# A two-tensor join of layer 2's partial sums: on VectorE four slots later, or on GpSimd at the group's end

## The chip, the cores and the metric

One core of a Trainium2 chip. The time is the device time of one execution in microseconds (us). Engines are named as in the profile: PE (TensorE; PEld is its weight load), DVE (VectorE), ACT (ScalarE), POOL (GpSimd) and SP (SyncE, which here issues most of the DMAs).

## The reference

A recommender model for a batch of 512: 39 embedding rows of 16 numbers for each sample, a compressed interaction network of three layers, and a small perceptron on top.

```python
e = jnp.stack([tbl_0[ids[:, 0]], ..., tbl_38[ids[:, 38]]], axis=1)     # 512 x 39 x 16
x0 = xk = e
for W in (f0, f1, f2):
    z = jnp.einsum('bfd,bgd->bfgd', x0, xk).reshape(b, f * g, d)
    xk = jnp.einsum('bpd,pm->bmd', z, W)                               # 512 x 128 x 16
    outs.append(xk)
z = jnp.sum(jnp.concatenate(outs, axis=1), axis=-1)                    # 512 x 384
h = jnp.maximum(jnp.concatenate([z, dense_ctx], axis=1) @ W_top1 + b_top1, 0.0)
h = jnp.maximum(h @ W_top2 + b_top2, 0.0)
y = h @ W_top3
```

## The kernel before

The batch is cut into 4 chunks of 128 samples and each chunk into 4 groups, so there are 16 groups, G0 to G15. A group has 512 columns (sample, d), which are four tiles of 128. Every engine has its own program, written out by hand in a fixed order; semaphores alone tie the engines together.

**Layer 2** is most of the work. For each tile of a group, TensorE multiplies the layer-1 result (split in a high and a low part, so three matmuls: lines 851 to 853) by the weights of four of the 39 fields at a time. Ten such blocks for four tiles make 40 units, which are laid out in 10 slots of four units. The product of each field must then be scaled by the embedding value and summed over the fields. Units of even blocks go to VectorE, which multiplies and adds in one instruction into `xd` (line 722, `fma`). Units of odd blocks go to ScalarE, which scales them into `scaled` (line 512), and GpSimd adds these up (lines 439 to 446, `add`) into `xp`. The slots 0 to 4 are the first pair of tiles (p = 0), the slots 5 to 9 the second (p = 1). Units go through four PSUM banks, two for VectorE (`tt` = 0, 1) and two for ScalarE, and TensorE waits for a bank to come free before it starts the next unit in it.

**The join** `join_x2(G)` adds a group's `xp` to its `xd`: 128x512 numbers, both operands in SBUF. VectorE makes it in slot 3 of the next group, behind the `fma` and the pair products of that slot. It counts `x2_ready` up, for which TensorE's layer 3 (`layer3_g`, line 864) waits, two slots or more later. The last group has a join of its own, in two halves (`join_last`).

**Layer 1 of the next group** runs between: VectorE forms pair products in PSUM (`form_pairs`, line 680), ScalarE keeps a rounded copy (line 481), VectorE the rest (line 688), and TensorE multiplies (lines 829 to 834). Before a group's first pair product ScalarE copies the group's `base` rows into PSUM; for group G + 2 it does that in slot 8 of group G (`keep_base`, line 487), ahead of that slot's scaling, and waits there for the DMA of `base`.

**GpSimd** also issues the embedding gathers (line 413, one per table and chunk): those of the chunks 2 and 3, 39 each, stand between its additions, five for each pair of tiles, from G2's second half on; chunk 2's last gather is in the first half of G6, chunk 3's in the first half of G10. SP waits for all of a chunk's gathers, then stores them in eight DMAs to DRAM in laps (lines 270 and 271), and only then loads `base` (lines 319 and 320) and the rest for the group after next from there.

The additions of a pair of tiles: step 0 needs the first two scaled blocks, each further step up to 3 one more, and the steps 4 and 5 fold the sum to 128 columns and write `xp`. ScalarE may write a block of `scaled` again when `pool_added` says that the pair before is through with it; the latest of these is the block of slots 3 and 8, which waits for step 5 of the pair before.

Of the kernel before, what the change touches and what calls it, by code (L numbers as in the profile page):

```python
# [9 lines left out]
ALU = mybir.AluOpType  # L10
# [6 lines left out]
GPC = 4  # L17
GROUPS = CHUNKS * GPC
# [23 lines left out]
FMAS = TPG * VOFF[-1]  # L42
SKEWED = (0, 1, 8, 9)
SCALED = TPG * BLOCKS // 2
ADDS = PAIRS * 2 * (BLOCKS // 2 + 1)
# [57 lines left out]
def fma_order(s):  # L103


    n = NF[2 * (s % 5)]
    if s in SKEWED:
        return [(0, 0)] + [x for i in range(n - 1) for x in ((i + 1, 0), (i, 1))] + [(n - 1, 1)]
    return [(i, tt) for i in range(n) for tt in range(2)]
# [17 lines left out]
def gather_plan():  # L127


    plan = {}  # L130
    for c in range(1, CHUNKS):
        todo = [(c, f) for f in range(F)]
        if c == 1:
            del todo[:EARLY]
            phases = range(0, 5)
        else:
            first = 2 * GPC * (c - 2) + 5
            phases = range(first, first + 2 * GPC)
        n = -(-len(todo) // len(phases))
        for i, x in enumerate(todo):  # L140
            plan.setdefault((phases[i // n], i % n), []).append(x)
    return plan


def build(nc, ids, tables, w0a_d, w0b_d, f1, f2, wt1_d, wtd_d, wt2_d, bt2_d, wt3_d, dense_t, rank_d, small_d, small_ids,
# [10 lines left out]
    with ctx:  # L156
        def sb(name, shape, dt=F32):
            return ctx.enter_context(nc.sbuf_tensor(name, shape, dt))

        def sem(name):  # L160
            return ctx.enter_context(nc.semaphore(name))
# [25 lines left out]
        xd = sb("xd", [P, GPC, TPG, M])  # L187
        xp = sb("xp", [P, 2, TPG, M])
# [67 lines left out]
        fma_done = sem("fma_done")  # L256
        act_scaled = sem("act_scaled")
        last_added = sem("last_added")
        pool_added = sem("pool_added")
        x2_ready = sem("x2_ready")  # L260
# [139 lines left out]
        @block.gpsimd  # L400
        def _(pool):
            nc.gpsimd.memset(ident[:], 0.0).then_inc(ident_zero, 1)
            pool.wait_ge(ident_zero, 1)
            nc.gpsimd.affine_select(out=ident[:], in_=ident[:], compare_op=ALU.not_equal, fill=1.0, base=0,
                                    pattern=[[-1, P]], channel_multiplier=1).then_inc(ident_ok, 1)

            def gather(c, f):

                if c >= 2 and f == 0:
                    for n in range(GPC):  # L410
                        pool.wait_ge(et_stored[n], 32 * (c - 1))
                    pool.wait_ge(ep_ready, c - 1)
                nc.gpsimd.indirect_dma_start(  # L413
                    out=e_next[:, c % 2, f, :], out_offset=None, in_=tables[f],
                    in_offset=bass.IndirectOffsetOnAxis(ap=idx_all[:, c, f:f + 1], axis=0)).then_inc(gathered[c % 2], 16)

            pool.wait_ge(ids_in, 16)
            for f in others:
                gather(0, f)

            pool.wait_ge(w1h_ok, 2)
            nc.gpsimd.tensor_tensor(w1l[:, W1_CUT:], w1_raw[:, W1_CUT:], w1h[:, W1_CUT:].bitcast(F32),
                                    ALU.subtract).then_inc(w1l_ok, 1)
            for f in range(EARLY):
                gather(1, f)

            def add(G, p, step, tt, alone=False):

                n = 12 * p + 2 * step + tt
                if alone:  # L430
                    n = 12 * p + 6 + step - 3 + 1
                if step < 4:

                    pool.wait_ge(act_scaled, SCALED * G + 10 * p + 2 * (step + 1) + tt + 1)
                if step > 0:
                    pool.wait_ge(pool_added, ADDS * G + n - 1)
                s = [scaled[:, 2 * ja + tt, :] for ja in range(5)]
                if step < 3:
                    nc.gpsimd.tensor_tensor(s[step + 1], s[step], s[step + 1], ALU.add).then_inc(pool_added, 1)  # L439
                elif step == 3:  # L440
                    nc.gpsimd.tensor_tensor(s[3], s[3], s[4], ALU.add).then_inc(pool_added, 1)  # L441
                elif step == 4:
                    nc.gpsimd.tensor_tensor(s[3][:, 0:2 * M], s[3][:, 0:2 * M], s[3][:, 2 * M:4 * M],  # L443
                                            ALU.add).then_inc(pool_added, 1)
                else:
                    nc.gpsimd.tensor_tensor(xp[:, G % 2, 2 * p + tt, :], s[3][:, 0:M], s[3][:, M:2 * M],
                                            ALU.add).then_inc(pool_added, 1)

            plan = gather_plan()
            for G in range(GROUPS):  # L450
                for p in range(PAIRS):
                    for step in range(6):
                        alone = G == GROUPS - 1 and p == 1 and step >= 3
                        if step == 5 and p == 0 and G >= 2:
                            pool.wait_ge(x2_ready, G - 1)
                        add(G, p, step, 0, alone and step > 3)
                        if not alone:
                            add(G, p, step, 1)
                        for c, f in plan.get((PAIRS * G + p, step), []):
                            gather(c, f)  # L460


        @block.scalar
# [129 lines left out]
        def _(dve):  # L593
# [112 lines left out]
            def fma(G, s, i, tt):  # L706

                p, j = s // 5, 2 * (s % 5)
                tile, f = 2 * p + tt, FOFF[j] + i
                if i == 0:  # L710
                    dve.wait_ge(y_ready, UNITS * G + 4 * s + tt + 1)
                e_col = e_bd[:, G // GPC % 2, TPG * (G % GPC) + tile, f:f + 1]
                y = l2_ps[:, tt, i * M:(i + 1) * M]
                acc = xd[:, G % GPC, tile, :]
                if f == 0:
                    if G >= GPC:
                        dve.wait_ge(g_done, TPG * (G - GPC) + tile + 1)
                    nc.vector.tensor_scalar(acc, y, e_col, None, ALU.mult).then_inc(fma_done, 1)
                else:
                    before = fma_count(s, i - 1, tt) if i else fma_count(s - 1, NF[j - 2] - 1, tt)  # L720
                    dve.wait_ge(fma_done, FMAS * G + before)
                    nc.vector.scalar_tensor_tensor(out=acc, in0=y, scalar=e_col, in1=acc, op0=ALU.mult,  # L722
                                                   op1=ALU.add).then_inc(fma_done, 1)
# [6 lines left out]
                nc.vector.tensor_tensor(xd[:, n % GPC, 2 * p:2 * p + 2], xd[:, n % GPC, 2 * p:2 * p + 2],  # L730
                                        xp[:, n % 2, 2 * p:2 * p + 2], ALU.add).then_inc(x2_ready, 1)

            def join_x2(G):

                dve.wait_ge(fma_done, FMAS * (G + 1))
                dve.wait_ge(pool_added, ADDS * (G + 1))
                nc.vector.tensor_tensor(xd[:, G % GPC], xd[:, G % GPC], xp[:, G % 2], ALU.add).then_inc(x2_ready, 1)  # L737

            def relu_h1(c, bank):
                dve.wait_ge(h1_done, c + 1)  # L740
                nc.vector.tensor_scalar(h1s[:], bank[:], 0.0, None, ALU.max).then_inc(h1_ready, 1)
# [30 lines left out]
            for G in range(GROUPS):  # L772
                c, gi = G // GPC, G % GPC
                ahead = G + 1 < GROUPS
                if gi == 0:
                    dve.wait_ge(e_in, 16 * (c + 1))
                for s in range(SLOTS):
                    L = SLOTS * gi + s
                    for i, tt in fma_order(s):
                        fma(G, s, i, tt)  # L780
                    if ahead and 1 <= s <= KT:
                        keep_pair_lo(G + 1, s - 1)
                    if ahead and s < KT:
                        if G > 0 or s > 0:
                            dve.wait_ge(pair_lo, KT * G + s)
                        form_pairs(G + 1, s)
                    if ahead and s == KT + 1:
                        keep_x1_lo(G + 1)
                    if ahead and s == KT + 2:
                        sum_z1(G + 1)  # L790
                    if s == 3 and G > 0:
                        join_x2(G - 1)
                    if not ahead and s == SLOTS - 2:
                        join_last(0)
                    if c > 0 and L == RELU1_AT:
                        relu_h1(c - 1, l3_ps)
                    if c > 0 and L == RELU2_AT:
                        relu_h2(c - 1)
                    if c > 0 and L == Y_AT:
                        keep_y(c - 1)  # L800
# [271 lines left out]
```

## Time and profile before

| | |
|---|---|
| median of 3 runs | 692.49 us (692.31 to 694.32) |
| the profiled execution's own time | 695.78 us |
| its span in the trace | 694.0 us |
| mean granted TensorE clock | 0.97 |
| PE / DVE / POOL / ACT busy | 92% / 81% / 78% / 70% |
| GpSimd, slice by slice (tenths) | 6878999949989997979889997976577666757540 |

The span has a prologue (to 56.55 us, where the first layer-2 matmul starts), 16 groups of 32 to 42 us, and a tail of some 25 us behind the last group. A busy share is a mean over all of it. The line of tenths cuts the span into 40 slices of 17.4 us; GpSimd is near full up to the middle, while there are gathers, and at six or seven tenths behind.

### The profile page before, as it was taken

What the parts mean: (1) busy time and instruction counts of PE and PEld (TensorE: products, weight loads), DVE (VectorE), ACT (ScalarE), POOL (GpSimd) and SP (SyncE); (2) the same over time, 40 slices, a digit from 0 to 9 for tenths busy, and PEclk for the clock granted to TensorE, in tenths of its full rate; (3) what the DMA queues carried; (4) which work ended last, traced back from release to release, by engine and by line L of the source; (5) the groups of instructions that cost most, each with busy time, mean ns of one, the idle gap of its engine ahead of it and who ended that gap; (6) DMA issues with size and microseconds to landing.
All of it is one profiled execution on the core that took longest, in us unless ns stands there. A gap on an engine that the chain in (4) does not pass through costs nothing.

```text
span 694.0 us, 11242 instructions
## 1 busy us (share of the span) xinstructions
PE 641.9 (92%) x2951; PEld 514.2 (74%) x2951; DVE 563.6 (81%) x1541; ACT 484.1 (70%) x1530; POOL 538.0 (78%) x523
## 2 busy tenths in 40 slices
PE   5539999969999999999999999999999999999977
PEld 5316877757777878887777878887777888887757
DVE  3937999989889798898789898899789898987440
ACT  3505888749887776768887776768887776767750
POOL 6878999949989997979889997976577666757540
PEclk9759999989999999999999999999999999999978
DMA  8297832143221231035311231035311221000000
GB/s 272 43 203 202 274 83 80 23 127 85 73 66 65 69 91 52 13 48 160 100 53 64 75 86 54 11 51 157 95 54 61 76 80 58 3 2 0 1 2 0
DMA packets 70931, 53.93 MB, mean 78 GB/s; under 512 B 55201, under 2 KB 57361, under 8 KB 70530
## 3 DMA queue, kind: packets, MB, share of 16 engines
q1 hardware_dynamic: 58482, 51.07, 25.3%
q0 software_dynamic: 4320, 1.11, 1.7%
q10 hardware_dynamic: 8064, 1.02, 1.1%
q8 instruction: 23, 0.38, 0.2%
q14 instruction: 42, 0.34, 0.2%
HBM read 49.90 MB, written 3.28 MB: 77 GB/s over the span
## 4 chain that ended last, share of the span: by engine, by line
PE 74%; DVE 16%; issue 5%; DMA 3%; ACT 1%; SPq 1%; DVEq 0%
PE l_ps L851 18%; PE l_ps L853 17%; PE l_ps L852 17%; DVE xd L722 9%; PE l_ps L864 5%; PE l_ps L872 5%; PE l_ps L829 2%; PE l_ps L830 2%; PE l_ps L831 2%; DVE xd L737 2%; DVE pl L688 2%; PE l_ps L956 1%; DMA w<-in_small 1%; PE l_ps L905 1%; PE l_ps L944 1%
## 5 line engine op out<-in xcount | busy, mean ns | idle before, releaser
L512 ACT ACTIVATE scaled<-l_ps,e_bd 128x128 f32<-128x128 f32 x1280 | 347.6, 384 | 98.4 <-PE l_ps L853 95.7
L722 DVE SCALAR_TENSOR_TENSOR xd<-l_ps,e_bd,xd 128x128 f32<-128x128 f32 x1152 | 330.5, 343 | 67.2 <-PE l_ps L853 62.4
L439 POOL TENSOR_TENSOR scaled<-scaled 128x512 f32<-128x512 f32 x192 | 246.1, 1305 | 89.2 <-ACT scaled L512 88.6
L851 PE MATMUL l_ps<-w1h,x1h 128*128 128x512 f32 (+1 forms) x640 | 281.0, 439 | 16.0 <-DVE xd L722 14.5
L853 PE MATMUL l_ps<-w1h,x1l 128*128 128x512 f32 (+1 forms) x640 | 249.9, 390 | 0.0
L852 PE MATMUL l_ps<-w1l,x1h 128*128 128x512 f32 (+1 forms) x640 | 249.8, 390 | 0.0
L851 PEld LDWEIGHTS l_ps<-w1h,x1h 128*128 128x128 f32 x640 | 121.1, 189 | 55.5 <-DVE xd L722 25.0
L413 POOL DMA_INDIRECT e_next<-in_tbl,idx_all x135 | 134.0, 993 | 28.2 <-issue 15.2
L853 PEld LDWEIGHTS l_ps<-w1h,x1l 128*128 128x128 f32 x640 | 120.6, 188 | 26.0
L852 PEld LDWEIGHTS l_ps<-w1l,x1h 128*128 128x128 f32 x640 | 121.4, 190 | 20.5
L441 POOL TENSOR_TENSOR scaled<-scaled 128x512 f32<-128x512 f32 x63 | 79.8, 1291 | 11.4 <-ACT scaled L512 10.8
L481 ACT CAST ph<-pair_ps 128x512 fp32r<-128x512 f32 (+1 forms) x105 | 67.0, 638 | 20.4 <-DVE pair_ps L680 19.8
L680 DVE TENSOR_TENSOR pair_ps<-base_ps,shifted 128x512 f32<-128x512 f32 (+1 forms) x105 | 73.2, 698 | 3.1
L872 PEld LDWEIGHTS l_ps<-gs,w 128*128 128x128 f32 x312 | 54.8, 198 | 10.0
L522 ACT COPY gs<-l_ps 128x320 f32<-128x320 f32 x62 | 47.2, 762 | 21.0 <-PE l_ps L864 21.0
L688 DVE TENSOR_TENSOR pl<-pair_ps,ph 128x512 fp32r<-128x512 f32 x90 | 61.0, 678 | 0.0
L872 PE MATMUL l_ps<-gs,w 128*128 128x128 f32 x312 | 55.6, 282 | 0.0
L864 PE MATMUL l_ps<-eblk,xd 128*128 128x320 f32 x124 | 45.3, 449 | 4.4 <-DVE xd L730 3.4
L443 POOL TENSOR_TENSOR scaled<-scaled 128x256 f32<-128x256 f32 x63 | 46.1, 757 | 0.4
L829 PE MATMUL l_ps<-ph,w0h 128*128 128x512 f32 x90 | 36.7, 408 | 0.0
L831 PE MATMUL l_ps<-ph,w0l 128*128 128x512 f32 x90 | 35.7, 397 | 0.0
L830 PE MATMUL l_ps<-pl,w0h 128*128 128x512 f32 x90 | 35.6, 396 | 0.0
(80 smaller groups left out, 410.9 us busy)
## 6 DMA issues: line engine op xcount, KB each, us to landing
shifted<-et_dram SPq DMA_DIRECT2D x48, 468.0 KB
base<-et_dram SPq DMA_DIRECT2D x16, 234.0 KB
base<-et_dram SPq DMA_DIRECT2D x92, 40.0 KB
shifted<-et_dram SPq DMA_DIRECT2D x92, 40.0 KB
gs<-in_f SPq DMA_DIRECT2D x1, 2496.0 KB, 15.2
w<-in_f SPq DMA_DIRECT2D x1, 2496.0 KB, 9.3
e_next<-in_tbl,idx_all POOLq DMA_INDIRECT x135
shifted<-et_dram SPq DMA_DIRECT2D x48, 44.0 KB
```

Of the source, the lines that this page charges most:

```text
L413: nc.gpsimd.indirect_dma_start(out=e_next[:, c % 2, f, :], out_offset=None, in_=tables[f], in_offset=bass.IndirectOffsetOnAxis(ap=idx_all[ ...
L439: nc.gpsimd.tensor_tensor(s[step + 1], s[step], s[step + 1], ALU.add).then_inc(pool_added, 1)
L441: nc.gpsimd.tensor_tensor(s[3], s[3], s[4], ALU.add).then_inc(pool_added, 1)
L512: last = nc.scalar.activation(scaled[:, 2 * ja + tt, i * M:(i + 1) * M], l2_ps[:, 2 + tt, i * M:(i + 1) * M], ACT.Copy, scale=e[:, FOFF[j] ...
L680: nc.vector.tensor_tensor(pair_ps[0:r, :], base_ps[0:r, :], shifted[0:r, t, :], ALU.mult).then_inc(pairs_ok, 1)
L688: nc.vector.tensor_tensor(to[0:r, n % 2, :], pair_ps[0:r, :], ph[0:r, n % 2, :].bitcast(F32), ALU.subtract).then_inc(pair_lo, 1)
L722: nc.vector.scalar_tensor_tensor(out=acc, in0=y, scalar=e_col, in1=acc, op0=ALU.mult, op1=ALU.add).then_inc(fma_done, 1)
L851: nc.tensor.matmul(y, xh, w1h[:, rows], start=True, stop=False)
L852: nc.tensor.matmul(y, xh, w1l[:, rows], start=False, stop=False)
L853: nc.tensor.matmul(y, xl, w1h[:, rows], start=False, stop=True).then_inc(y_ready, 1)
L864: nc.tensor.matmul(bank[:, 0:SB8 * FG], xd[:, q // TPG, q % TPG, :], eblk[:, q, :], start=True, stop=True).then_inc(g_done, 1)
L872: mm = nc.tensor.matmul(l3_ps[:, 0:P], w2[:, f, :], gs[:, f, :], start=(f == 0), stop=(f == F - 1))
```

## The change

The join of G0 to G14 is written in GpSimd's program, behind step 5 of the group's second pair, instead of in VectorE's, slot 3 of the next group. The operation, its operands and the two semaphores that it waits for are the same, and so is the semaphore that it counts up. The join of the last group stays on VectorE.

```diff
+            def join_x2(G):
+
+                pool.wait_ge(fma_done, FMAS * (G + 1))
+                pool.wait_ge(pool_added, ADDS * (G + 1))
+                nc.gpsimd.tensor_tensor(xd[:, G % GPC], xd[:, G % GPC], xp[:, G % 2], ALU.add).then_inc(x2_ready, 1)
+
             plan = gather_plan()
             for G in range(GROUPS):
                 for p in range(PAIRS):
@@
                         for c, f in plan.get((PAIRS * G + p, step), []):
                             gather(c, f)
+                if G + 1 < GROUPS:
+                    join_x2(G)
@@
-            def join_x2(G):
-
-                dve.wait_ge(fma_done, FMAS * (G + 1))
-                dve.wait_ge(pool_added, ADDS * (G + 1))
-                nc.vector.tensor_tensor(xd[:, G % GPC], xd[:, G % GPC], xp[:, G % 2], ALU.add).then_inc(x2_ready, 1)
-
@@
-                    if s == 3 and G > 0:
-                        join_x2(G - 1)
```

VectorE's program before, from the end of slot 1 to slot 4 of G1 (l_ps is `l2_ps`; line 737 is the join):

```order
L688 TENSOR_TENSOR pl<-pair_ps,ph 128x512
L680 TENSOR_TENSOR pair_ps<-base_ps,shifted 128x512
L722 SCALAR_TENSOR_TENSOR xd<-l_ps,e_bd,xd 128x128 x8
L688 TENSOR_TENSOR pl<-pair_ps,ph 128x512
L680 TENSOR_TENSOR pair_ps<-base_ps,shifted 128x512
L737 TENSOR_TENSOR xd<-xd,xp 128x512
L722 SCALAR_TENSOR_TENSOR xd<-l_ps,e_bd,xd 128x128 x8
L688 TENSOR_TENSOR pl<-pair_ps,ph 128x512
```

In the changed program the row of line 737 is gone, and the eight `fma` of slot 4 follow the pair product at once; nothing else of VectorE moves.

GpSimd's changed program, from the end of G5 to the fold of G6's first pair (the number behind `in_tbl` is the table; 38 is the last of chunk 2; line 453 is the join):

```order
L413 DMA e_next<-in_tbl_34,idx_all 128x16
L446 TENSOR_TENSOR xp<-scaled 128x128 x2
L453 TENSOR_TENSOR xd<-xd,xp 128x512
L439 TENSOR_TENSOR scaled<-scaled 128x512 x2
L413 DMA e_next<-in_tbl_35,idx_all 128x16
L439 TENSOR_TENSOR scaled<-scaled 128x512 x2
L413 DMA e_next<-in_tbl_36,idx_all 128x16
L439 TENSOR_TENSOR scaled<-scaled 128x512 x2
L413 DMA e_next<-in_tbl_37,idx_all 128x16
L441 TENSOR_TENSOR scaled<-scaled 128x512 x2
L413 DMA e_next<-in_tbl_38,idx_all 128x16
```

The join now stands ahead of all additions and gathers of the next group; in the program before, the same rows stand there without line 453.

## Rows read from the trace of the kernel before

**Rows 1.** Waits of PE: engine, line <- releaser: us in total, times, longest.

```profile
PE l_ps L851 <- DVE xd L722: 14.5, 9, 6.6
```

**Rows 2.** Windows: one group each, G0, G1, G2, G4, G5, G6, G12, G13, G14.

```profile
core 0: us, PE busy (x) PEld busy (x) DVE busy (x) ACT busy (x) POOL busy (x), PEclk, DMA share, GB/s
56.55:88.79 32.24, 32.24 (x139) 25.44 (x140) 30.59 (x91) 25.50 (x86) 28.82 (x28) 1.00 0.72 229
88.79:122.17 33.38, 32.47 (x141) 25.40 (x140) 32.32 (x94) 26.77 (x92) 31.99 (x33) 1.00 0.29 82
122.17:163.69 41.52, 34.92 (x141) 27.24 (x140) 38.30 (x94) 27.11 (x90) 30.63 (x30) 0.92 0.29 70
...
202.88:239.91 37.03, 35.84 (x161) 28.45 (x160) 33.26 (x95) 29.42 (x96) 35.30 (x35) 1.00 0.22 66
239.91:279.89 39.98, 38.67 (x203) 32.78 (x201) 34.69 (x94) 26.77 (x91) 34.95 (x36) 1.00 0.27 70
279.89:318.92 39.03, 38.42 (x196) 31.78 (x195) 34.71 (x94) 28.06 (x93) 33.60 (x34) 1.00 0.29 66
...
514.58:551.21 36.63, 35.84 (x161) 28.45 (x160) 32.85 (x95) 29.41 (x96) 25.90 (x25) 1.00 0.20 64
551.21:589.75 38.54, 38.54 (x203) 32.77 (x201) 33.26 (x94) 26.77 (x91) 25.18 (x24) 1.00 0.25 70
589.75:627.93 38.18, 38.18 (x196) 31.70 (x195) 33.27 (x94) 26.35 (x91) 25.22 (x24) 1.00 0.01 2
```

**Rows 3.** One line, the join: duration in ns, least/median/most, and first and last start.

```profile
L737 DVE TENSOR_TENSOR xd<-xd,xp x15: 681/1532/7135, 102.7 to 641.3; 128x512 f32<-128x512 f32 x15
```

**Rows 4.** Timeline of DVE, then of POOL, in G2: start, us.

```profile
136.12 7.13 DVE L737 TENSOR_TENSOR xd<-xd,xp 128x512 f32<-128x512 f32 x1
...
135.19 4.99 POOL L439 TENSOR_TENSOR scaled<-scaled 128x512 f32<-128x512 f32 x4
140.15 2.47 POOL L441 TENSOR_TENSOR scaled<-scaled 128x512 f32<-128x512 f32 x2
```

**Rows 5.** Lines by shape: busy us, mean ns, idle before.

```profile
L439 POOL TENSOR_TENSOR scaled<-scaled 128x512 f32<-128x512 f32 x192 | 246.1, 1305 | 89.2 <-ACT scaled L512 88.6
```

**Rows 6.** Timeline of POOL in G6: gathers of chunk 2, the second the last.

```profile
297.85 1.24 POOL L413 DMA_INDIRECT e_next<-in_tbl,idx_all  x1 [0.16 <-POOL scaled L439]
...
301.85 0.95 POOL L413 DMA_INDIRECT e_next<-in_tbl,idx_all  x1
```

**Rows 7.** Waits of POOL, 97.4 to 302.8 us, then 302.8 to 458.6 us.

```profile
POOL scaled L439 <- ACT scaled L512: 15.0, 7, 10.0
...
POOL scaled L439 <- ACT scaled L512: 10.5, 8, 3.7
```

**Rows 8.** Timeline of SP in G6: the first store of laps, the loads of `base`.

```profile
304.21 0.33 SPq L270 DMA_DIRECT2D et_dram<-e_next  x1
...
309.02 0.84 SPq L319 DMA_DIRECT2D base<-et_dram  x1
309.90 0.52 SPq L320 DMA_DIRECT2D base<-et_dram  x1
```

**Rows 9.** DMA issues by line: count, KB each, median us to landing.

```profile
eblk<-e_dram SPq DMA_DIRECT2D x32, 40.0 KB, 2.2
...
e_bd<-e_dram SPq DMA_DIRECT2D x3, 320.0 KB, 3.6
```

**Rows 10.** Timeline of ACT in G6, slot 8, then of PE, slot 9's third unit.

```profile
314.44 0.60 ACT L487 COPY base_ps<-base 128x512 f32<-128x512 f32 x1
314.96 2.18 ACT L512 ACTIVATE scaled<-l_ps,e_bd 128x128 f32<-128x128 f32 x8
...
317.45 0.39 PE L851 MATMUL l_ps<-w1h,x1h 128*128 128x512 f32 x1
```

**Rows 11.** Timeline of POOL and ACT in G4: G3's last step 5, slot 3's scaling.

```profile
210.93 0.89 POOL L446 TENSOR_TENSOR xp<-scaled 128x128 f32<-128x128 f32 x2
...
215.07 2.17 ACT L512 ACTIVATE scaled<-l_ps,e_bd 128x128 f32<-128x128 f32 x8 [0.83 <-PE l_ps L853]
```

## The prediction

> **What bounds the kernel now.** I begin with who TensorE waits for. Its only waits for VectorE behind the first layer-2 matmul and ahead of the tail are nine of line 851 for line 722, 14.5 us in all, the longest 6.6 [rows 1]. To see where they lie I read one window for each group [rows 2]. In G13 and G14 PE busy equals the length of the window: TensorE sets the time alone there. In G1, G2, G4, G5, G6 and G12 the length is more than PE busy, by 0.91, 6.60, 1.19, 1.31, 0.61 and 0.79 us. The windows of G8, G9 and G10 repeat those of G4, G5 and G6 to 0.1 us and are not shown; G3, G7 and G11 have their length within 0.2 us of PE busy.
>
> Then I look for what VectorE does ahead of these waits. The join of line 737 takes 681 ns at the least, 1532 at the median and 7135 at the most, for one and the same shape [rows 3]. The longest shows why: it starts at 136.12 in G2 and ends at 143.25, and GpSimd adds without a pause from 135.19 to 142.62 [rows 4]. I read it so: the join, with both inputs in SBUF, gets through when GpSimd stands still, and is held up while GpSimd adds. Behind it stand the eight `fma` of slot 4, which free the banks that TensorE waits for. So the join is paid twice on VectorE, with its own 0.7 us and with GpSimd's additions.
>
> **The change part by part.** *What is removed.* The cost of a join is the length of its group less that of a group with the same matmuls and no stall. G0 does what G1 and G2 do: 33.38 - 32.24 = 1.14 and 41.52 - 32.24 = 9.28. In G2 the granted clock is 0.92 against 1.00 in all other windows, so that 6.60 us of idle time and some 2.7 us of slower matmuls behind it make the 9.28. G4 and G12 have one PE busy, 35.84: 37.03 - 35.84 = 1.19 and 36.63 - 35.84 = 0.79. G5 against G13: 39.98 - 38.54 = 1.44. G6 against G14: 39.03 - 38.18 = 0.85 [rows 2]. G8, G9 and G10 again cost 1.19 + 1.44 + 0.85 = 3.48. The sum is 1.14 + 9.28 + 3.48 + 3.48 + 0.79 = **18.2 us**, of which 13.9 lie ahead of slot 8 of G6, 3.5 between there and slot 8 of G10, and 0.8 behind.
>
> *What is added.* One addition of 128x512 on GpSimd, of which 192 took 1305 ns each [rows 5]. It waits for the addition right ahead of it; the gather that stands behind an addition pays 0.16 us for that. VectorE's last `fma` of the group is long done, so that wait is free. Against this, VectorE's join no longer holds GpSimd up: the gather that met it took 1.24 us, another 0.95 [rows 6]. So a join costs GpSimd between 1.25 - 0.29 = 1.0 (the pace of the four in [rows 4], no pause) and 1.31 + 0.16 = 1.47 us (nothing given back); I take 1.31 + 0.16 - 0.29 = **1.2**, since both rows are of this same place. In G11 to G14 it is hidden: GpSimd is busy for 25 to 26 of 37 us.
>
> *Where it is not hidden.* With ten gathers a group, GpSimd is busy for 35.3 of 37.0 us in G4 [rows 2], and the change shortens the group to 35.8 while it adds 1.2. GpSimd falls behind. The last gather of a chunk has a listener on the critical engine: SP stores and reloads what it fetched, and ScalarE takes `base` in slot 8 of G6 and of G10, ahead of that slot's scaling, on which TensorE waits. In G6 the last gather ends at 302.80 [rows 6], SP's first store follows at 304.21 and the loads of `base` at 309.02 and 309.90 [rows 8]. Their landing has no row; loads of SP of 40 and 320 KB took 2.2 and 3.6 us [rows 9], so these of 234 and 22 KB are in by 309.90 + 2.2 = 312.1 to 309.02 + 3.6 = 312.6. ScalarE comes for them at 314.44 [rows 10]: 1.8 to 2.3 us of slack, and I take 2.2. Behind that, half of the scaling from 314.96 is done at 316.05, and TensorE needs it at 317.45 [rows 10]: 1.4 more. So GpSimd may come **3.6 us** late against TensorE at this gather for nothing.
>
> How late does it come? From G1's first addition at 97.4 to 302.8 it waited for ScalarE for 15.0 us [rows 7]. If it waits no more, and carries the six joins of G0 to G5, its last gather is 15.0 - 6 x 1.2 = 7.8 us earlier than before. TensorE could be 13.9 earlier. The lateness is 6.1, less 3.6 leaves a stall of **2.5 us** in slot 8 of G6. This stall gives GpSimd its lead back, and its next waits (10.5 us up to the last gather of G10, the longest 3.7 [rows 7]) come for the most part in G6 and G7, before it is late again. I count 2.7 of them as still to be used up, about a quarter, in G9. Three joins, 3.6, less 2.7 make it 0.9 later, and TensorE is 3.5 faster: 4.4 late against 3.6, a stall of **0.8 us** in G10. In G2 the single gather of chunk 1 stands behind the first step of the first pair, early enough.
>
> GpSimd's additions have a second listener, ScalarE's scaling of slots 3 and 8, which waits for step 5 of the pair before. In G4 step 5 ends at 211.82 and the scaling starts at 215.07 [rows 11]: 3.2 us. By then GpSimd can be 3 x 1.2 + 1.14 + 9.28 - 10.0 = 4.0 late, less what shorter waits give in G3 (5.0 us of the 15.0 are such, spread up to G6). I count nothing and keep 0.8 for the range.
>
> *Sum.* 18.2 - 2.5 - 0.8 = 14.9 us. Of the profiled execution's 695.8 us that leaves 680.9. The median of the runs stands 3.3 below that execution, and I take the saving as the same: 692.5 - 14.9 = **677.6 us**.
>
> If c is the cost of a join on GpSimd, the same steps give a saving of 25.7 - 9c: (15.0 - 6c + 3.6) up to G6, (2.7 - 3c + 3.6) up to G10, and 0.8 behind; it can't exceed 18.2. The ends of c give 25.7 - 9.0 = 16.7 and 25.7 - 13.2 = 12.5.
>
> **The rivals.** *The cover holds everywhere.* GpSimd's lateness finds more waits to use up than I count, or ScalarE is not held by `base`. The whole 18.2 us come: 674.3. For it: no row shows ScalarE waiting for GpSimd, and the slack in slot 3 grows where groups are long. Against it: the 15.0 us of waits are all there is ahead of G6.
>
> *GpSimd becomes the bound.* The join costs more than its shape, say 1.9 us, because its wait comes behind two short folds, or the release of slot 3 binds as well. The saving is 25.7 - 17.1 = 8.6: 683.9. For it: GpSimd has no idle slice up to the middle of the span. Against it: 192 additions of this shape took 1.3.
>
> *Slower.* By the same sum the change saves nothing at c = 2.9 us and costs 4 us at 3.3, which gives 696.5: TensorE would then stall in slot 8 of G6 and G10 for more than the joins cost now. Only an addition more than twice as long as those in rows 5 does that.
>
> *The work is simply on the dearer engine.* The same addition takes 1305 ns on GpSimd [rows 5] and 681 on VectorE when nothing holds it [rows 3]. If both were on the path alike, 15 x 0.62 = 9.4 us would be added: 701.9. The Trainium skill ("GPSIMD Engine Reference", section "Engine selection") says just this: an elementwise operation with two inputs belongs on VectorE, GpSimd being about twice as slow. The trace agrees on the ratio for the undisturbed join; but the median join of this kernel takes 1532 ns on VectorE, and it is VectorE's, not GpSimd's, that TensorE is seen to wait for.
>
> *The moved wait goes elsewhere.* VectorE's slot 4 could be held by something else when the join is gone, and nothing changes: 692.5. Against it: G13 and G14, with the same work in slot 4, run at PE busy [rows 2].
>
> **How the numbers follow.** The likeliest is my sum, 677.6, with 0.50, and it takes in joins of 1.0 to 1.47 us (675.8 to 680.0). The full cover has 0.24, the bound on GpSimd 0.20, no change 0.03, slower by either way 0.03. The range has to leave out 2 in 10 at most: below, the full cover's 674.3 less what runs of one kernel differ by (692.3 to 694.3); above, the dearer join's 683.9 and the 0.8 of slot 3. That is 672.5 to 685.0. By 0.3% (2.1 us), which is about what a measurement of this kernel can tell from no change, the first three cases are all faster: 0.94 faster, 0.03 the same, 0.03 slower.
>
> **What would show it.** Right: no wait of line 851 for line 722 longer than a few tenths; G1 and G2 at 32.2 us with a granted clock of 1.00; the join on GpSimd at 1.3 us; GpSimd's additions without waits for ScalarE up to G6; ScalarE waiting 2 to 5 us for `base` in slot 8 of G6, and less or nothing in G10. Wrong: a join on GpSimd over 1.7 us; scalings in slots 3 or 8 that wait for line 446; new stalls of TensorE in G1 to G4, where I count none; or a stall in G6 that is as long as the saving ahead of it, since then the gathers and not the join would be the term that I mis-sized.

## The result and the profile after

| | before | changed |
|---|---|---|
| median | 693.12 us (692.31 to 694.32, 4 runs) | 682.82 us (682.14 to 683.29, 4 runs) |
| profiled execution, own time / span | 695.78 / 694.0 us | 682.58 / 680.8 us |

The ratio is 0.9843, with a 95% interval of 0.9825 to 0.9862: faster by 1.6%, some 10 us. That is inside the range of the forecast (672.5 to 685.0) and near its upper end; 14.9 us were forecast. It is outside the 675.8 to 680.0 that the prediction gave for its own sum.

First who waits for whom. The wait of line 851 for line 722 [rows 1] is gone from TensorE's list. In its place stands one for ScalarE:

```profile
PE l_ps L851 <- ACT scaled L520: 5.5, 2, 4.3
```

The windows of the groups show where. As in [rows 2], each line is one group from TensorE's first matmul to the next group's; here they are G1, G2, G4, G5, G6, G7, G8, G9, G10, G11, G12.

```profile
core 0: us, PE busy (x) PEld busy (x) DVE busy (x) ACT busy (x) POOL busy (x), PEclk, DMA share, GB/s
...
88.10:120.32 32.22, 32.22 (x141) 25.49 (x140) 31.15 (x93) 26.75 (x92) 30.89 (x31) 1.00 0.34 85
120.32:152.81 32.49, 32.44 (x140) 25.57 (x140) 31.33 (x94) 27.12 (x90) 31.49 (x32) 1.00 0.29 58
...
192.00:227.63 35.63, 35.63 (x160) 28.55 (x160) 31.84 (x94) 29.36 (x96) 33.90 (x34) 1.00 0.24 69
227.63:266.04 38.41, 38.41 (x203) 32.70 (x201) 32.10 (x93) 26.74 (x91) 36.54 (x37) 1.00 0.28 73
266.04:309.94 43.90, 39.58 (x197) 32.69 (x195) 33.82 (x97) 28.08 (x93) 39.22 (x39) 0.96 0.23 47
309.94:351.15 41.21, 41.03 (x168) 31.59 (x167) 31.19 (x91) 34.34 (x103) 35.08 (x35) 0.96 0.34 97
351.15:386.79 35.64, 35.64 (x160) 28.55 (x160) 31.83 (x94) 29.34 (x96) 33.76 (x34) 1.00 0.24 69
386.79:425.20 38.41, 38.41 (x203) 32.70 (x201) 32.12 (x93) 26.74 (x91) 36.50 (x37) 1.00 0.26 73
425.20:465.03 39.83, 38.62 (x197) 31.71 (x195) 33.82 (x97) 27.20 (x90) 34.13 (x34) 1.00 0.24 44
465.03:505.12 40.09, 39.87 (x168) 30.18 (x167) 31.07 (x91) 35.25 (x106) 26.03 (x26) 1.00 0.36 105
505.12:540.74 35.62, 35.62 (x160) 28.50 (x160) 31.83 (x94) 29.35 (x96) 26.71 (x26) 1.00 0.21 66
```

G1, G2, G4, G5, G8, G9 and G12 now have the length of their PE busy time, to 0.05 us. Against [rows 2], and 37.05 and 39.91 us for G8 and G9 of the kernel before, they are shorter by 1.16, 9.03, 1.40, 1.57, 1.41, 1.50 and 1.01 us. G6 has become longer, 43.90 us, where G14 does the same work in 38.2, and so have G7 (41.21 for 39.83 before), G10 (39.83 for 39.05) and, by 0.3, G11.

The place in G6 is ScalarE's slot 8, and SP's loads ahead of it. SP's timeline shows the first store, the two loads of `base`:

```profile
296.43 0.33 SPq L270 DMA_DIRECT2D et_dram<-e_next  x1
...
301.25 1.57 SPq L319 DMA_DIRECT2D base<-et_dram  x1
302.86 0.52 SPq L320 DMA_DIRECT2D base<-et_dram  x1
```

ScalarE's timeline shows the copy of `base`, with its wait in brackets, and the scalings that stand behind it:

```profile
305.50 0.59 ACT L495 COPY base_ps<-base 128x512 f32<-128x512 f32 x1 [5.68 <-DMA base<-et_dram]
306.02 2.17 ACT L520 ACTIVATE scaled<-l_ps,e_bd 128x128 f32<-128x128 f32 x8
```

TensorE's timeline shows what waits for them, and how it goes on:

```profile
307.21 0.79 PE L851 MATMUL l_ps<-w1h,x1h 128*128 128x512 f32 x1 [4.33 <-ACT scaled L520]
307.80 0.63 PE L852 MATMUL l_ps<-w1l,x1h 128*128 128x512 f32 x1
```

In [rows 10] this copy waited for nothing. Windows over the stretch behind the wait give the granted clock (the number behind the busy times):

```profile
305.00:307.80 2.80, 0.59 (x1) 0.50 (x2) 0.81 (x3) 2.30 (x9) 0.56 (x1) 0.78 0.73 237
307.80:309.94 2.14, 2.14 (x7) 1.64 (x5) 0.00 (x0) 2.14 (x6) 2.00 (x3) 0.50 0.67 224
309.94:314.68 4.74, 4.74 (x17) 3.79 (x16) 2.61 (x9) 2.37 (x10) 4.55 (x5) 0.63 0.52 155
314.68:318.00 3.32, 3.32 (x17) 2.61 (x16) 2.70 (x9) 2.73 (x11) 3.15 (x5) 1.00 0.25 54
```

After 4.33 us of idle time TensorE runs at 0.50 of its clock, the lower of its two levels, until some 313.4 us (the 0.63 is the mean of a window that ends behind that). So the wait costs G6 5.7 us (43.90 less 38.17) and G7 another 1.4 (41.21 less 39.83).

The page of the profile follows the chain of work that ended last back from the last instruction, step by step to what released it. The engines' shares of that chain have changed hands. Before, then changed:

```profile
PE 74%; DVE 16%; issue 5%; DMA 3%; ACT 1%; SPq 1%; DVEq 0%
```

```profile
POOL 46%; PE 39%; issue 5%; SPq 3%; ACT 3%; DMA 3%; DVE 1%; POOLq 0%; ACTq 0%; DVEq 0%
```

The line of the join stands on GpSimd now:

```profile
L453 POOL TENSOR_TENSOR xd<-xd,xp 128x512 f32<-128x512 f32 x15 | 19.4, 1294 | 2.2
```

The chain leads back through GpSimd's additions and gathers up to the gathers of G6 and G10. The join takes 1294 ns there, with 2.2 / 15 = 0.15 us of idle time ahead of each.

### The profile page after: what moved, and what is told of

The parts are those of the page before. It is cut to its first block, busy times and chain, and to the rows that moved or that the text cites. A ratio compares the mean times of both kernels' runs of the same rounds, so it can differ in the third digit from the quotient of the medians.

```text
span 680.8 us, 11242 instructions
## 1 busy us (share of the span) xinstructions
PE 637.9 (94%) x2951; PEld 511.8 (75%) x2951; DVE 537.3 (79%) x1526; ACT 483.8 (71%) x1530; POOL 555.1 (82%) x538
## 4 chain that ended last, share of the span: by engine, by line
POOL 46%; PE 39%; issue 5%; SPq 3%; ACT 3%; DMA 3%; DVE 1%; POOLq 0%; ACTq 0%; DVEq 0%
POOL scaled L439 17%; POOL e_next L413 16%; PE l_ps L851 9%; PE l_ps L853 9%; PE l_ps L852 9%; POOL scaled L441 6%; PE l_ps L864 4%; POOL scaled L443 3%; PE l_ps L872 3%; ACT scaled L520 2%; POOL xp L446 2%; POOL xd L453 2%; SPq L271 1%; PE l_ps L829 1%; PE l_ps L830 1%
## 5 line engine op out<-in xcount | busy, mean ns | idle before, releaser
L441 POOL TENSOR_TENSOR scaled<-scaled 128x512 f32<-128x512 f32 x63 | 80.1, 1298 | 13.5 <-ACT scaled L520 13.2
L726 DVE TENSOR_SCALAR xd<-l_ps,e_bd 128x128 f32<-128x128 f32 x64 | 22.4, 349 | 19.4 <-PE l_ps L853 19.3
```

## The experiments

The theory: VectorE's join was held up by GpSimd because both its operands lie in SBUF; the change removes that; what it loses again is one wait, ScalarE's for `base` in slot 8 of G6 and G10, behind gathers that GpSimd issues late. The rival: GpSimd as a whole is the bound now, and the wait for `base` only the place where it shows.

**late_base.** ScalarE's copy of `base`, in the groups in which it waits for a new chunk, moves behind the scalings of slot 9.

```diff
-                        if G + 2 < GROUPS:
+                        if G + 2 < GROUPS and gi != 2:
                             keep_base(G + 2)
...
                     scale(G, s, 1)
+                    if G + 2 < GROUPS and gi == 2 and s == SLOTS - 1:
+                        keep_base(G + 2)
```

> The changed kernel, with ScalarE's copy of base in G2, G6 and G10 moved from ahead of slot 8's scalings to behind slot 9's. Theory (what the change loses is ScalarE's wait for base behind the late gathers, with the slower TensorE clock behind it: in G6 and G7 5.7 and 1.4 us, in G10 and G11 1.7 and 0.3): G6 at 38.2 us, G10 at 38.2, time 673 to 676 us. Rival (GpSimd itself is the bound, and the wait for base only the place where it is seen): the loss moves to slots 3 and 8, ScalarE waits there for GpSimd's fold, time 679 to 683.

Measured: 673.65 us (673.12 to 675.25, 5 runs), ratio to the kernel before 0.9716 (0.969 to 0.9741). It beats both kernels. The windows of G6 and G10:

```profile
265.60:303.76 38.16, 38.16 (x196) 31.70 (x195) 32.25 (x93) 27.50 (x92) 36.24 (x37) 1.00 0.18 26
417.64:455.81 38.17, 38.17 (x196) 31.71 (x195) 32.25 (x93) 27.53 (x92) 34.72 (x34) 1.00 0.21 38
```

ScalarE's timeline in G6 shows the copy, now without a wait:

```profile
303.19 2.17 ACT L520 ACTIVATE scaled<-l_ps,e_bd 128x128 f32<-128x128 f32 x8 [0.34 <-PE l_ps L855]
305.20 0.65 ACT L495 COPY base_ps<-base 128x512 f32<-128x512 f32 x1
```

No wait of ScalarE for GpSimd appears in slots 3 and 8 instead: the rival falls. GpSimd is about as late as in the changed kernel: its last gather of chunk 2 ends at 294.05, 28.5 us behind the start of G6, against 29.0 there (295.05 less 266.04). It only meets no listener.

**psum_join.** The kernel before, with VectorE's join, but the second operand is `base_ps` in PSUM. The sums of the odd blocks are so left out of the result.

```diff
-                nc.vector.tensor_tensor(xd[:, G % GPC], xd[:, G % GPC], xp[:, G % 2], ALU.add).then_inc(x2_ready, 1)
+                nc.vector.tensor_tensor(xd[:, G % GPC], xd[:, G % GPC],
+                                        base_ps[:].rearrange("p (t m) -> p t m", m=M), ALU.add).then_inc(x2_ready, 1)
```

> The kernel before, join on VectorE in slot 3, but its second operand is base_ps in PSUM instead of xp in SBUF; the sums of the odd blocks are so left out of the result. Theory (VectorE is held up by GpSimd's additions because both of the join's operands lie in SBUF): every join 0.68 to 0.72 us, no wait of TensorE for VectorE over 0.3, no late gather, time 674 to 678. Rival (the join's own 0.7 us and its place in slot 3 are the cost): stalls as before in G1 to G10, time 688 to 693.

Measured: 677.73 us (676.41 to 677.85, 4 runs), ratio 0.9763 (0.9734 to 0.9793). The line of the join, as in [rows 3], with least, median and most:

```profile
L737 DVE TENSOR_TENSOR xd<-xd,base_ps x15: 676/677/678, 101.8 to 623.2; 128x512 f32<-128x512 f32 x15
```

In place of the 14.5 us of [rows 1] stand

```profile
PE l_ps L852 <- DVE xd L722: 0.2, 1, 0.2
```

The order, the engine, the waits and the size are those of before; only the second operand has changed, and with it where it lies; the join takes 676 to 678 ns every time. So its second operand in SBUF is what held it up. That GpSimd was writing the operand itself is no rival in [rows 4]: its additions there, lines 439 and 441, write `scaled`, not `xp`. What VectorE's own 0.68 us costs in slot 4 can be read here too, from two of this kernel's windows, G1 and G4:

```profile
87.87:120.52 32.65, 32.51 (x141) 25.44 (x140) 31.58 (x94) 26.85 (x92) 31.25 (x32) 1.00 0.32 84
192.33:228.33 36.00, 35.86 (x160) 28.45 (x160) 32.23 (x95) 29.47 (x96) 34.21 (x35) 1.00 0.24 68
```

They are 0.4 us longer than in the changed kernel (32.22 and 35.63); VectorE's instruction is what this program has more there. G5 and G6 (38.37 and 38.17) show no such cost. The four groups G1, G4, G8 and G12 make up some 1.5 of the 4.1 us by which this kernel's median stands above late_base's; in the traces the rest lies in the prologue and in the tail, which is told below.

**two_joins.** The changed kernel with a second, equal addition behind each join, so that `xp` is added twice.

```diff
-                ... ALU.add).then_inc(x2_ready, 1)
+                ... ALU.add).then_inc(joined_once, 1)
+                pool.wait_ge(joined_once, G + 1)
+                nc.gpsimd.tensor_tensor(xd[:, G % GPC], xd[:, G % GPC], xp[:, G % 2], ALU.add).then_inc(x2_ready, 1)
```

> The changed kernel with a second, equal addition behind each join on GpSimd (xp is added twice). Theory: GpSimd's time up to the last gather of a chunk is on the path. Each join adds 1.3 + 0.15; by 25.7 - 9c the loss is 9 x 1.45 = 13 us, less what the release of slots 3 and 8 shifts: 692 to 698 us, so about the time of the kernel before, with G6's slot 8 waiting 8 us longer. Rival (GpSimd's additions are hidden, only the order of the gathers in G6 counts): under 686.

Measured: 695.58 us (692.53 to 697.14, 10 runs), ratio 1.0019 (1.0000 to 1.0038), 12.8 us above the changed kernel's median where 13 were expected. ScalarE's waits, then TensorE's for it:

```profile
ACT base_ps L498 <- DMA base<-et_dram: 20.0, 4, 9.6
...
ACT scaled L523 <- POOL xp L447: 9.7, 5, 3.0
```

```profile
PE l_ps L854 <- ACT scaled L523: 15.1, 4, 8.2
```

The longest wait for `base` is 9.6 us, 3.9 more than in the changed kernel, and not 8 more: here the second listener, the release of slots 3 and 8, takes its part (5 waits of ScalarE for GpSimd's last fold, up to 3.0 us). TensorE waits for ScalarE for 15.1 us, 9.6 more than in the changed kernel (5.5); the 4.9 of them in G10 are now followed by half the clock too, as in G6. So the total per join came out as expected, but in part from what the formula 25.7 - 9c does not contain, the waits in slots 3 and 8 and the slower clock; that it met the number is in part luck. The whole gain of the change is gone with one more addition a group.

**small_join.** The changed kernel with the join on 8 of 128 columns of each tile; the other columns of `xp` are left out of the result.

```diff
-                nc.gpsimd.tensor_tensor(xd[:, G % GPC], xd[:, G % GPC], xp[:, G % 2], ALU.add)...
+                nc.gpsimd.tensor_tensor(xd[:, G % GPC, :, 0:8], xd[:, G % GPC, :, 0:8], xp[:, G % 2, :, 0:8], ALU.add)...
```

> The changed kernel, with the join on GpSimd cut to 8 of 128 columns of each tile (the rest of the odd blocks' sums is left out of the result). Theory: a join of some 0.2 us lets the gathers of G6 end about 7 us earlier than in the changed kernel; ScalarE's wait for base in G6 and G10 is under 1 us, time 673 to 676. Rival (TensorE's faster groups alone make the gathers late, the join's 1.3 us being small): ScalarE still waits 3 us or more in G6, time 679 to 682.

Measured: 674.73 us (673.36 to 676.72, 4 runs), ratio 0.9736 (0.9705 to 0.9766). The join, then G6 and G10:

```profile
L453 POOL TENSOR_TENSOR xd<-xd,xp 128x32 f32<-128x32 f32 x15 | 3.8, 252 | 2.1
```

```profile
266.15:304.30 38.15, 38.15 (x196) 31.69 (x195) 32.24 (x93) 27.94 (x93) 33.77 (x35) 1.00 0.28 56
418.16:456.34 38.18, 38.18 (x197) 31.70 (x195) 32.25 (x93) 27.95 (x93) 31.84 (x32) 1.00 0.27 59
```

With joins of 252 ns the last gather of chunk 2 ends at 289.32, 5.7 us sooner than in the changed kernel (some 7 were expected), and the copy of `base` waits for nothing in its old place in G2, G6 and G10. TensorE's faster groups alone don't make the gathers late; the join's 1.3 us does. The time is that of late_base within the intervals.

**base_first.** The changed kernel, with SP's loads of `base` ahead of the last four stores of laps.

```diff
                     for n in range(GPC):
+                        if n == 2:
+                            load_base(G + 2)
                         store_laps(sp, c + 1, n)
+                elif G + 2 < GROUPS:
+                    load_base(G + 2)
                 if G + 2 < GROUPS:
-                    load_base(G + 2)
```

> The changed kernel, with SP's loads of base ahead of the last four of the eight stores of laps in G2, G6 and G10; copy of base in slot 8 as before. Theory (the path runs from the last gather through SP's stores to the loads of base and to ScalarE): base is issued some 1.7 us sooner, ScalarE's waits in G6 and G10 fall from 5.7 and 2.5 to about 4.0 and 0.8, G10's stall is gone, time 678 to 681 us. Rival (ScalarE is held by something else in slot 8, or the loads only wait longer for DMA engines that the stores keep busy): waits and time as in the changed kernel, 682 to 684.

Measured: 677.01 us (676.65 to 677.18, 4 runs), ratio 0.9754 (0.9729 to 0.978), better than expected. SP's and ScalarE's timelines in G6:

```profile
298.98 0.84 SPq L319 DMA_DIRECT2D base<-et_dram  x1
```

```profile
302.62 0.59 ACT L498 COPY base_ps<-base 128x512 f32<-128x512 f32 x1 [2.13 <-DMA base<-et_dram]
```

The load is issued 2.3 us sooner against the changed kernel's 301.25, issuing it takes 0.84 and not 1.57 us, ScalarE comes 0.7 us later in this execution (G6 starts at 266.65 for 266.04), and the wait falls from 5.68 to 2.13, where 4.0 was expected; in G10 it is 0.63 for 0.8. The windows of G6 and G7:

```profile
266.65:306.17 39.52, 38.68 (x196) 31.75 (x195) 33.51 (x97) 27.13 (x90) 37.60 (x38) 1.00 0.18 25
306.17:346.28 40.11, 39.87 (x168) 30.24 (x167) 31.46 (x93) 35.19 (x106) 35.81 (x36) 1.00 0.46 127
```

With the short wait the clock stays at 1.00. The shorter wait and the clock are the part of the gain that was not expected. The path from the last gather through SP's stores to ScalarE is shown.

**old_join_late_base.** The kernel before with late_base's move (the diff above) and VectorE's join.

> The kernel before, join on VectorE, with the copy of base in G2, G6 and G10 behind slot 9's scalings as in late_base. Theory (in the kernel before the gathers are early enough, so that this move pays only together with the join on GpSimd): 691 to 695 us, the same within 0.3%, VectorE's joins and TensorE's waits behind them as before. Rival (the place of this copy costs time by itself, whoever makes the join): 684 to 688.

Measured: 694.36 us (691.86 to 696.16, 10 runs), ratio 1.0001 (0.9986 to 1.0017): the same. TensorE's wait is that of [rows 1]:

```profile
PE l_ps L853 <- DVE xd L724: 14.6, 9, 6.6
```

The move pays nothing by itself; it pays 9 us where the join has made the gathers late.

**before_again.** The kernel before, for a second trace.

> The kernel before once more, unchanged, for a second trace of it. Theory (the profiled execution of before was among its slower ones because the join in G2 met a long row of GpSimd's additions): a time of 692 to 694 goes with a shorter join and a shorter G2 than 7.1 and 41.5 us. Rival (the 2 to 3 us lie in the prologue or are spread over all groups): G2 within 0.5 us of 41.5 at any time.

Measured: 691.59 us in one run, span 689.8. Here my theory falls. The joins and G2 are those of the first trace:

```profile
L737 DVE TENSOR_TENSOR xd<-xd,xp x15: 677/1543/7165, 100.9 to 639.4; 128x512 f32<-128x512 f32 x15
```

```profile
120.29:161.68 41.39, 34.76 (x141) 27.13 (x140) 38.34 (x94) 27.18 (x90) 30.63 (x30) 0.92 0.30 70
663.10:689.80 26.70, 18.73 (x127) 16.45 (x125) 5.45 (x13) 4.82 (x13) 4.07 (x4) 0.94 0.00 1
```

The second line is the tail. In the first trace of the same kernel it reads

```profile
665.00:694.00 29.00, 21.05 (x126) 18.11 (x125) 5.39 (x13) 4.97 (x13) 4.01 (x4) 0.81 0.00 1
```

The two executions differ by 4.2 us of span: 2.3 in this tail, at a granted clock of 0.81 against 0.94, and 1.9 in the prologue (the first layer-2 matmul starts at 54.65 against 56.55). The 15 groups G0 to G14 take 571.4 us in both.

## Why the prediction was right, and where a size was off

**VectorE's stalls: right.** 18.2 us were forecast for their removal. Measured are 17.1 in the seven clean groups above, and 0.87 each in G6 and G10 (39.03 and 39.05 less late_base's 38.17, where no stall is left): 18.8. G2 keeps its clock of 1.00 and gives back the slower matmuls as well. The cause was argued from one row and is shown by psum_join. One part of my reading of that row was wrong: the join in G2 did not wait until GpSimd stood still, as the last section shows.

**The cost on GpSimd: right.** 1.2 us a join was the term. GpSimd waits for ScalarE no more between 97.6 and 295.1 us, as forecast, and the last gather of chunk 2 ends at 295.05, 7.75 us sooner than in [rows 6]; 7.8 was the forecast. GpSimd is through with G0's additions at 97.4 us in the one trace and at 97.5 in the other, so the six joins used up 15.0 - 7.75 = 7.25 us, 1.21 each. Each takes 1.30 and 0.15 of wait; a part comes back because the 48 gathers of that stretch take 960 ns each, and 986 in the kernel before, 0.2 us for each join.

**The stall in slot 8 of G6: right in place, too small.** "less 3.6 leaves a stall of 2.5 us" is the term that was mis-sized: G6 and G7 lose 5.7 + 1.4 = 7.1 us, G10 and G11 1.66 + 0.27 = 1.9 instead of 0.8. ScalarE's wait of 5.68 in G6 is also over the 2 to 5 us that I gave as a sign of being right. Three things make up the difference in G6. TensorE came to slot 8 14.7 us sooner, not 13.9; 0.7 of that are the prologue's (55.84 against 56.55). The slack of 2.2 at `base` was taken from landing times of other loads; the copy started 4.25 us behind SP's issue (301.25 to 305.50) where 3.2 were counted, and 0.7 of that is the issue itself, 1.57 us long instead of 0.84. ScalarE so waited 5.7 instead of 3.9 us. The 1.4 us behind it were right: TensorE was idle for 5.68 - 1.4 = 4.3. The third is a term that I had left out altogether: idle for 4.33 us, TensorE came back at half its clock, which cost 2.8 us more in G6 and G7. I had read the same thing in G2 of the kernel before and priced it there, and did not ask it of the stall that I forecast myself. In G10 ScalarE waited for 2.49 us and TensorE for 1.2 (5.5 less 4.3), where my figures come to 2.2 and 0.8; where the rest of the 1.9 comes from was not followed up.

**The sum.** 18.8 gained, 7.1 + 1.9 lost leave 9.8 us; the groups G0 to G14 fell by 9.9 (571.4 to 561.5), the medians by 10.3. So the measured time lies within the range because the range was drawn out to a rival's 683.9 and 0.8 more, not because the sum held; that much of it is luck. The profiled execution fell by 13.2, 2.6 of it in the tail (66.07 to 63.47 us from G15's start) and 0.7 in the prologue. Taking the saving, and not the time, over to the median came nearer; but before_again's tail of 63.78 us doesn't show that the slow tail is that one execution's alone. Ahead of its last matmuls of line 864, TensorE waits 3.43 or 3.44 us in all four traces of kernels with the join on VectorE, and those four matmuls then take 2.50 us in three of them (before, psum_join, old_join_late_base); with the join on GpSimd it waits 3.13 or 3.14 us, and they take 1.34 or 1.35 in all five. Some of the tail may so belong to the change. How often it comes in executions without a trace is not known.

**The rivals.** The full cover is what late_base and small_join give, 673.7 and 674.7 for 674.3. The time of the changed kernel is near that of "GpSimd becomes the bound" (683.9), but not by its reason: the join cost 1.2 us, not 1.9, and the release of slots 3 and 8 held nobody up. Its slope is near what two_joins shows: 1.2 and another 1.45 make c = 2.65, at which my sum leaves a saving of 1.9 us; measured is none (ratio 1.0019), so the point from which the change saves nothing lies a little below the 2.9 that I gave. The rule that an elementwise operation belongs on VectorE (the Trainium skill, "GPSIMD Engine Reference", section "Engine selection") would have left the join where it was. Its ratio of two holds here, 1294 to 677 ns, and it decided nothing, since VectorE's join took 0.68 us in three groups only and 1.3 to 7.1 in the others.

## What to carry to other kernels

The price of an operation on one engine is not its least duration: read the least and the most of its line, and ask which engine is running while the most is paid. When work moves to an engine that is off the critical path but nearly full, follow what it issues as well as what it computes, up to the first instruction on the critical engine that listens, and move that listener before giving up the change; here that took a few lines and nearly doubled the gain. And where a forecast contains a stall of the matrix engine, ask of it what the trace shows of such stalls already: the clock that follows.

## What the runs showed of the hardware that was not expected

VectorE's two-input addition from SBUF did not get in between GpSimd's additions of 128x512. From 136.12 us on it waited through the rest of one and five more in a row, and ended at 143.25 [rows 4], and 7165 ns in another trace show that this was no accident; with one operand in PSUM the spread is 676 to 678 ns. GpSimd did not stand still for it: its next, narrower additions start at 142.58, without a pause. The join of some 0.68 us that ends at 143.25 runs beside their start, and the two take 1.93 us, where a pair like them takes 1.43 elsewhere (in G6 at 302.82).

```profile
142.58 1.93 POOL L443 TENSOR_TENSOR scaled<-scaled 128x256 f32<-128x256 f32 x2
...
302.82 1.43 POOL L443 TENSOR_TENSOR scaled<-scaled 128x256 f32<-128x256 f32 x2
```

The Trainium skill ("SBUF — State Buffer", section "SBUF: two separate sides") says that, of a VectorE instruction with two inputs in SBUF and a GpSimd instruction that reads SBUF, the one that starts first has the shared ports for the whole of its instruction and the other is blocked. The trace agrees that it blocks, and differs in how long: not for the rest of one instruction of 1.3 us, but through five more. What decides when it gets in was not tried.

TensorE's clock after a stall: 4.33 us of idle time in G6, and 6.60 in G2 of the kernel before, were each followed by a stretch at half the clock; the stall of 1.2 us in G10 (39.83 less 38.62 busy) was not, nor was base_first's of 0.8 in G6. How long it stands idle does not tell it alone. These are the tail's waits in the first trace of the kernel before, in its second, and in the changed kernel, with the four matmuls behind them:

```profile
670.44 2.50 PE L864 MATMUL l_ps<-eblk,xd 128*128 128x320 f32 x4 [3.44 <-DVE xd L730]
```

```profile
668.60 1.34 PE L864 MATMUL l_ps<-eblk,xd 128*128 128x320 f32 x4 [3.43 <-DVE xd L730]
```

```profile
659.58 1.34 PE L864 MATMUL l_ps<-eblk,xd 128*128 128x320 f32 x4 [3.14 <-DVE xd L738]
```

The first two stood idle for the same time; the granted clock behind it was 0.50 in the first (670.44 to 673.00 us) and 0.96 in the second (668.60 to 670.73).
